# Dividing each first token load between two DMA queues in a one-core transformer block

### What is the reference?

```python
patches = _patchify(x, P)                 # 128 images x 16 tokens, 768 features each
h = silu(einsum('blk,kd->bld', patches, W1) + b1)
h = einsum('bld,de->ble', h, W2) + b2     # 256 features
h = layernorm(h + attn(h))
h = layernorm(h + ffn(h))
```

### Which lines change?

Partitions 0 to 95 of each first x slice stay on SyncE's queue. Partitions 96 to 127 go to ScalarE's, each directly behind the W1 slice of the same `t`. The semaphore of a slice now counts both parts, 16 from each.

```diff
             for t in range(KT):
-                sp.dma_start(xT[:, t, 0:TILES[0] * P], x[0][:, t, 0:TILES[0] * P]).then_inc(x_first[t], 16)
+                sp.dma_start(xT[0:96, t, 0:TILES[0] * P], x[0][0:96, t, 0:TILES[0] * P]).then_inc(x_first[t], 16)
...
-                        pe.wait_ge(x_first[t], 16)
+                        pe.wait_ge(x_first[t], 32)
                         pe.wait_ge(w_tok[t], 16)
...
             for t in range(KT):
                 act.dma_start(tokw_sb[:, t, :], tokw[:, t, :]).then_inc(w_tok[t], 16)
+                act.dma_start(xT[96:P, t, 0:TILES[0] * P], x[0][96:P, t, 0:TILES[0] * P]).then_inc(x_first[t], 16)
             act.dma_start(col[:, :], cols).then_inc(w_cols, 16)
```

### What did one profiled run look like?

How to read it: one execution, slowest core, us unless ns; L and a number is a source line. 1 busy time by engine, 2 the same in 40 slices (tenths; PEclk the granted TensorE clock), 3 DMA queues, 4 the chain that set the end, 5 groups by cost and what they waited for, 6 DMA issues and landing times. The chain is left out here.

```text
span 297.1 us, 4161 instructions
## 1 busy us (share of the span) xinstructions
PE 269.2 (91%) x1337; PEld 152.5 (51%) x1337; DVE 230.9 (78%) x454; ACT 178.5 (60%) x281; POOL 76.4 (26%) x72
## 2 busy tenths in 40 slices
PE   7989999999999999999899999998897967899480
PEld 2433454475454684654356755753465735555250
DVE  0026789874759988999897989999899866689855
ACT  2021143343179899444789995655899652989541
POOL 1001950023840305027600502066202500000001
PEclk9999999999999999999999999999999598799956
DMA  7787015000000003300000000000010000000101
GB/s 204 271 300 324 2 14 198 0 3 0 0 3 0 0 2 106 107 2 0 2 36 35 2 0 1 0 3 0 1 73 1 2 0 0 0 3 0 71 0 72
DMA packets 5189, 13.68 MB, mean 46 GB/s; under 512 B 752, under 2 KB 2096, under 8 KB 4784
## 3 DMA queue, kind: packets, MB, share of 16 engines
q1 hardware_dynamic: 3872, 12.13, 11.7%
q10 hardware_dynamic: 1296, 1.29, 1.4%
HBM read 11.32 MB, written 2.10 MB: 45 GB/s over the span
## 5 line engine op out<-in xcount | busy, mean ns | idle before, releaser
L1225 POOL TENSOR_TENSOR mix<-mix,h 128x512 f32<-128x512 f32 x40 | 49.9, 1272 | 90.3 <-DVE mix L964 90.2
L391 PE MATMUL bank<-xT,tokw_sb 128*128 128x512 f32 x96 | 43.8, 598 | 0.8 <-DMA tokw_sb<-in_tokw 0.7
L378 PE MATMUL bank<-mix,attw_sb 128*128 128x512 f32 x64 | 31.7, 622 | 0.4 <-DVE mix L964 0.3
L1242 POOL TENSOR_TENSOR rs<-mv,cst 128x2 f32<-128x2 f32 x16 | 11.2, 700 | 81.0 <-DVE mv L1065 80.7
L964 DVE SCALAR_TENSOR_TENSOR mix<-bank,col,delta 128x512 f32<-128x512 f32 x40 | 28.3, 743 | 4.1 <-PE bank L378 2.9
L391 PEld LDWEIGHTS bank<-xT,tokw_sb 128*128 128x128 f32 x96 | 17.5, 190 | 22.9 <-issue 19.7
L1235 POOL TENSOR_TENSOR ostd<-ovar,cst 128x8 f32<-128x8 f32 x8 | 14.2, 1784 | 45.5 <-DVE ovar L1042 45.4
L1111 DVE SCALAR_TENSOR_TENSOR y<-bank,col,y 128x480 f32<-128x480 f32 x29 | 20.7, 712 | 2.8 <-ACT y L824 2.6
L824 ACT ACTIVATE y<-bank,col 128x512 f32<-128x512 f32 x29 | 22.1, 777 | 0.6 <-PE bank L588 0.6
L629 PE MATMUL bank<-w2q,y 128*128 128x256 f16 x120 | 18.7, 312 | 4.0 <-ACT y L865 3.9
L680 ACT ACTIVATE ut<-bank,inv 128x512 f32<-128x512 f32 x32 | 21.0, 691 | 1.3 <-PE bank L579 1.3
(11 more groups left out here) (148 smaller groups left out, 501.9 us busy)
## 6 DMA issues: line engine op xcount, KB each, us to landing
xT<-in_x SPq DMA_DIRECT2D x6, 768.0 KB, 4.3
y<-in_ffw SPq DMA_DIRECT2D x2, 1024.0 KB, 9.1
out_dram<-h SPq DMA_DIRECT2D x8, 256.0 KB, 2.0
xT<-in_x SPq DMA_DIRECT2D x6, 256.0 KB, 6.2
attw_sb<-in_attw SPq DMA_DIRECT2D x1, 1088.0 KB, 6.5
tokw_sb<-in_tokw ACTq DMA_DIRECT2D x6, 128.0 KB, 6.4
tokw_sb<-in_tokw ACTq DMA_DIRECT2D x1, 256.0 KB, 7.2
cst<-in_consts ACTq DMA_DIRECT2D x1, 210.0 KB, 7.1
```

Of the source, the lines that this page charges most:

```text
L378: last = nc.tensor.matmul(ps(name, it)[0:rows, 0:TILES[it] * P], lhs[t], rhs[t], start=(t == 0), stop=(t == n - 1))
L391: last = nc.tensor.matmul(ps(f"z{j}", it)[:, 0:c], tokw_sb[:, t, j * P:(j + 1) * P], xT[:, t, 0:c], start=(t == 0), stop=(t == KT - 1))
L1225: nc.gpsimd.tensor_tensor(mix[:, n, 0:c], mix[:, n, 0:c], h0s[it % 2][:, j, 0:c], ALU.add).then_inc(made(f"pm{name}{j}", it)[0], 1)
```

### How long did it take before?

| | |
|---|---|
| median of 3 runs | 298.46 us (295.67 to 299.96) |
| profiled execution | 298.88 us, span 297.1 us |
| mean granted TensorE clock | 0.957 |
| PE busy | 269.2 us, 91% |
| DVE / ACT / POOL busy | 230.9 / 178.5 / 76.4 us |

### Did it help?

The kernel now needs 1.5% more time.

The changed kernel took 300.64 us, median of 6 runs (296.85 to 301.08), beside 298.27 us for the kernel before (6 runs, 293.42 to 299.96): 2.37 us or 0.8% more by the medians. The ratio is 1.0146, 95% interval 1.0098 to 1.0194; it leaves out runs that lie more than 1.5% above the quickest of the same kernel, which here drops long runs of the kernel before, and so it is larger than the ratio of the medians.

The account below looks back on a forecast made before the run. The prediction took the arrival of the first data to bound the kernel where the change acts. A start 0.5 us later, carried nearly whole, was put as +0.5 us on 298.46; it expected 298.8 us, range 296.0 to 301.0.

Parts of the forecast that it names:

- What bounds the kernel there: Start of the token product: the kernel is bounded by the arrival of its first data; PE waits for slice 1 until 6.95 us.
- Where slices 0, 1 and 2 would open: Token product on PE: slice 0 at 5.35 us against 5.13, slice 1 about 7.5 against 6.95, slice 2 near 8.2.
- What SyncE's shorter transfers would give back: SyncE's queue at the start: shorter transfers may give back part of the wait before 6.95 us; no size given.
- That a late start is carried to the end nearly whole: From PE's first run to the end: PE is 91% busy, so a late start reaches the end nearly whole, +0.5 us.
- its first term: Start of PE's unbroken run in the token product: some 0.5 us later than before.
- Biases and constants: Loads moved 3 us later, biases to about 14 us against ScalarE's first use at 14.20; free or a few tenths.
- Half the clock in the first product: Token product: ragged slices halve TensorE's clock, the 9.73 us run doubles, about 308 us; slower by over 2% had chance 0.03.

Follow-up runs that it names:

- run 426: Not a run label: "run" is a verb; packets counted 426 against 717, queues from 4 to 9 us, both x pieces on SyncE's queue, kernel measured 299.00 us.

### Why was the prediction wrong?

The main cause: in the changed kernel the third slice of the token product opens for TensorE at 9.84 us in place of 7.82 us. A slice now needs two transfers on ScalarE's queue, and the two queues land their transfers side by side, the k-th of one next to the k-th of the other. The slice is complete with the sixth transfer of that queue, at 9.8 us, and not with the third, at 7.7 us; ahead of it land transfers of later slices that PE doesn't need yet. The 2.02 us reach the end of the kernel: at an equal mean granted clock of 0.957 it took 300.89 and 301.08 us against 298.58 to 298.77, and the kernel before, held back to the same first eviction (16.20 us) by extra warm-up matmuls and nothing else, took 298.44 to 298.78 us where it otherwise takes 296.11 to 296.54 at a clock of 0.968.

- **What bounds the kernel there** was right: it is the arrival of the first slices. With only slices 3 to 5 divided, the third slice opened at 7.96 us, the first eviction came 0.14 us later than before, and the kernel took 296.66 us against 296.83.
- **Where slices 0, 1 and 2 would open** is the step that failed. The prediction took the time of the issue and added a landing time read from the kernel before: 5.35, 7.5 and 8.2 us. They opened at 6.12, 8.21 and 9.84 us. The issue times were forecast well (3.3 us for the last piece of slice 2, 3.10 measured). But a landing time of a queued transfer isn't a property of the transfer. In the kernel before, issues were 0.5 us apart and landing times grew by 0.4 to 1.4 us from one to the next (4.1, 5.5, 5.9, 6.5, 7.2, 7.7 us for x): the transfers were already waiting for each other, landing about 1.2 us apart in pairs, one of either queue. With a second transfer per slice on one queue, slice 2 is complete at twice as high a place in it. The last piece of slice 2 took 6.7 us to land, and not 4.9.
- **A longer issue list on ScalarE's queue isn't needed for it.** With both pieces on SyncE's queue and nothing on ScalarE's moved, the third slice opened at 9.43 us, while its weights were there at 7.0 us. In every divided kernel the last piece of slice 2 is issued at 3.0 to 3.1 us in place of 1.6 us. By itself that would not matter: with the shortest landing before, 4.1 us, it would be there at 7.2 us. It matters because the transfers ahead of it still have to land. When a quarter of the weights was moved the other way as well, so that both queues had two transfers per slice, the third slice opened at 8.26 us; but there the first transfer had landed 1.0 us sooner than in the other run with columns, and from it to the last piece of slice 2 passed 4.5 us in place of 4.6. Whether balance helps isn't shown.
- **Nor is it mainly the 96 and 32 partitions.** With the same bytes divided by columns over all 128 partitions the third slice opened at 9.31 us, with the change at 9.84 us, before at 7.82 us: 1.49 of the 2.02 us are there without partial sets, and 0.53 us at most belong to them. Landings of the same transfers differ by 0.5 us between executions, so this share is rough. The engines do move less with the partial sets, 0.90 MB in place of 1.12 between 6 and 9 us at nearly the same busy share.
- **What SyncE's shorter transfers would give back** was named and came out near nothing. Their landings were 0.3 to 0.8 us earlier (6.7 in place of 7.5 us for slice 2), but PE was by then waiting for the other queue.
- **That a late start is carried to the end nearly whole** was right, and the delayed start measured it: 1.9 to 2.7 us for 2.0 us at a clock of 0.968, 1.6 to 3.8 us over all clocks. The sum was therefore wrong by its first term, +0.5 us where +2.0 us was due. (With that term it gives 299.0 us; the forecast said 298.8.)
- **Biases and constants** were forecast as free or a few tenths. They are free as far as the runs show: the biases, issued at 7.0 us, landed by 12.4 us, and the wait ahead of the first eviction at 16.22 us is put down to PE. A cost of a few tenths would not show.
- **Half the clock in the first product**, named as the strongest way to a slower kernel, did happen in part. The first three records of the token product took 1.17 us each in place of 0.62, and the trace's record of full clock begins at 9.56 us in place of 5.06 us (ahead of it the printed clock is 1.00, which says nothing). It was not the fall that was foreseen: the clock rose later, behind a wait of 1.1 us between the last warm-up matmul and the first product. It cost nothing that shows, since the slow records lay ahead of the landing of slice 2 at 9.80 us and the run behind it was at full clock. With the division by columns it lasted to 10.11 us and cost 0.39 us.

The range ended at 301.0 us and holds the median of 300.64 us; the direction was forecast, the size came out four times too small. The ratio of 1.0146 is more than the 0.7% that 2.0 us make; it rests on the few shortest runs of the kernel before. Six runs against six at clocks that vary by execution are not enough to say whether the change also shifts how often the low clocks come; that stays open.

The Trainium skill's page "DMA: Bandwidth & Descriptors", section "Queues, rings and completion order", says that every DMA engine goes round the queues that have work and drains a whole packet of descriptors, some 9 to 17 of them, from one before it turns to the next. By that rule the transfers of two busy queues would land in turn. The runs agree: the k-th transfer of one queue lands beside the k-th of the other (9.8 us beside 10.1, 9.1 beside 9.3, 9.4 beside 10.4 for the sixth), while the single packets that the profile counts run 426 to 717. They would agree as well with service in the order of issue, and how many descriptors go in one turn they don't show. The Trainium skill's same page, section "Rules for kernel authors", advises against two transfers for disjoint halves of the partitions. Here the division into 96 and 32 rows, on two queues, measured 2.0 us of loss.

### What carries over to other kernels?

Before dividing a load that PE waits for, find its last piece's place in its queue, and add up the bytes that both queues land up to that place, those of later slices too. Dividing saves no bytes and lets later data pass ahead. In a profile, landing times that grow from one issue to the next while the issues are evenly spaced say that a queue is waiting for its turns, and such a landing time can't be added to a new issue time. Where run times follow the granted clock, compare runs at the same mean clock, and at all clocks that both kernels have; here that turned a spread of 7 us into one of 0.4 us at a clock of 0.968 and 0.9 us at 0.978 (at 0.962 it helped less, 296.08 to 298.34 us). A printed clock of 1.00 at the start of a kernel needs a look at the length of single matmuls. And compare landings from the first one: it moved by 1.0 us between two executions and could be taken for an effect of the edit.

### What did the runs show of the hardware?

- Transfers of 96 and 32 partitions made the DMA engines slower, not only for themselves: between 6 and 9 us the engines' busy share was 108% against 105% and they moved 0.90 MB against 1.12. With both on one queue it was 0.77 MB in the same 3 us. By columns over all partitions it was 1.10 MB. Why isn't shown by these runs.
- With W1 and x both divided by columns (packets of 256 to 1,536 bytes) 0.84 MB were moved between 6 and 9 us, at a busy share of 94%. Whether small pieces or the issues held it back isn't shown.
- A warm-up matmul of 128x512 bf16 began 0.43 us behind the last one up to 4.4 us and 0.22 us from 4.8 us on, which made 8 more of them worth 1.4 us and not 3.4 at the start of the products (5.13 to 6.49 us). The trace's record of the granted clock begins, at full clock, at 4.71 us in that run.
- When the full clock comes differs between kernels and executions: at 3.8 to 5.2 us in six of the profiles, at 9.56 and 10.11 us in the two where PE then waited 0.9 to 1.1 us behind the warm-up matmuls, which had all run at half of it. Where it had come at 3.77 us, with both pieces on one queue, later waits of 0.7 to 1.0 us did not take it away. That the wait is what delays it is suggested by these profiles, not tested.
